# VectorE's order in the attention loop: first quad's low queries and maxima ahead of the normalisation two groups on

### Which function is being tuned?

```python
x = x + xattn0(layernorm(x), ctx, mask)     # additive mask, 16 heads of 32, 154 keys
x = x + ffn0(layernorm(x))                  # sparse gates: top 32 of 512 in and out
x = x + xattn1(layernorm(x), ctx, ctx)      # biases, no mask
x = x + moe(layernorm(x))                   # 8 experts, the best one per token
# attention, per head: softmax(q @ k.T / sqrt(32) + mask) @ v, then the heads @ wo
```

### Which lines change?

In each body, the low query and the maxima of quad 0 of group n are issued by VectorE behind the statistics of nn and ahead of its normalisation. Quads 1 and 2 stay behind the normalisation. Both attention layers run this code.

```diff
@@ -882,9 +882,13 @@
                     keep(g - 1)
                 if nn is not None:
                     stats(nn)
+                if more:
+                    low_queries(n, 0)
+                    maxima(n, 0)
+                if nn is not None:
                     normalise(nn)
                 if more:
-                    for q in range(3):
+                    for q in (1, 2):
                         low_queries(n, q)
                         maxima(n, q)
                 dve.wait_ge(sem("pv_done"), at(ATT, "pv_done", G, QUADS + 2))
```

### What did one profiled run look like?

The page is one execution under the profiler, slowest core; times in us unless marked ns, Lnnn a source line. Parts: engine busy times, 40 slices in busy tenths (PEclk is TensorE's granted clock), DMA queues, the critical chain, the costliest instruction groups (busy, mean ns, idle before and its releaser), DMA issues.

```text
span 2147.6 us, 25115 instructions
## 1 busy us (share of the span) xinstructions
PE 1886.0 (88%) x6814; PEld 920.4 (43%) x6815; DVE 1248.0 (58%) x2669; ACT 739.0 (34%) x1406; POOL 627.5 (29%) x588
## 2 busy tenths in 40 slices
PE   5699999899997669999997689999999996779997
PEld 3344444444442424444444344444444443534443
DVE  5656666765661689999987535444544234634433
ACT  3153344334333755555453232233222321311110
POOL 2043334324324116666666211011101001511111
PEclk8799999999998669999999889999999998589999
DMA  5100100100000893000001000000000004532220
GB/s 164 36 30 7 36 29 6 36 17 1 15 10 1 271 378 116 0 0 0 0 0 44 0 1 1 1 0 1 1 0 0 1 0 180 199 97 76 79 80 32
DMA packets 57211, 104.51 MB, mean 49 GB/s; under 512 B 14382, under 2 KB 18478, under 8 KB 55216
## 3 DMA queue, kind: packets, MB, share of 16 engines
q1 hardware_dynamic: 51456, 86.75, 12.3%
q0 software_dynamic: 5680, 16.85, 2.0%
HBM read 51.60 MB, written 53.82 MB: 49 GB/s over the span
## 4 chain that ended last, share of the span: by engine, by line
PE 64%; DVE 13%; issue 11%; POOL 6%; ACT 4%; DMA 0%; DVEq 0%; ACTq 0%; POOLq 0%; SPq 0%
PE bank L520 9%; PE bank L626 8%; PE bank L1512 6%; PE bank L1528 4%; DVE mtmp L829 3%; PE bank L1087 3%; PE bank L598 3%; PE bank L603 3%; PE bank L601 2%; PE bank L567 2%; PE bank L604 2%; PE bank L1105 2%; PE bank L1071 2%; PE bank L537 2%; PE bank L573 1%
## 5 line engine op out<-in xcount | busy, mean ns | idle before, releaser
L520 PE MATMUL bank<-xnT,wq 128*128 128x512 f32 x512 | 249.5, 622 | 4.3 <-ACT xnT L690 1.5
L338 POOL TENSOR_TENSOR probs<-probs,mk_a 128x512 f32<-128x512 f32 x128 | 162.7, 1298 | 266.3 <-ACT probs L712 266.2
L626 PE MATMUL bank<-wo,attnT 128*128 128x512 f32 x512 | 226.2, 595 | 0.0
L360 POOL TENSOR_TENSOR rcl<-rc,rch 128x256 fp32r<-128x256 f32 x32 | 23.3, 728 | 435.4 <-ACT rch L774 435.4
L520 PEld LDWEIGHTS bank<-xnT,wq 128*128 128x128 f32 x512 | 93.8, 195 | 120.8 <-issue 114.2
L626 PEld LDWEIGHTS bank<-wo,attnT 128*128 128x128 f32 x512 | 97.1, 192 | 110.9 <-issue 105.7
L1512 PE MATMUL bank<-w_in,mxT 128*128 x312 | 142.6, 600 | 2.2 <-DVE mxT L1578 2.2
L712 ACT ACTIVATE probs<-bank 128x512 f32<-128x512 f32 x160 | 88.3, 596 | 135.3 <-PE bank L573 100.4
L714 ACT ACTIVATE probs<-bank 128x512 f32<-128x512 f32 x160 | 87.7, 597 | 131.2 <-PE bank L573 104.1
L1245 DVE MATCH_REPLACE8 Wk<-m,Wk 128x512 f32<-128x512 f32 x192 | 128.4, 677 | 0.0
L534 PE MATMUL bank<-kh,qh 128*128 128x512 f32 x256 | 87.5, 453 | 45.3 <-DVE ql L805 26.8
(11 more groups left out here) (247 smaller groups left out, 3620.9 us busy)
## 6 DMA issues: line engine op xcount, KB each, us to landing
sorted_tokens<-pad_row SPq DMA_DIRECT2D x3, 8514.0 KB, 49.0
x_res<-sorted_tokens SPq DMA_DIRECT2D x39, 258.0 KB, 2.7
sorted_tokens<-pad_row SPq DMA_DIRECT2D x1, 8772.0 KB, 57.5
x_res<-in_x SPq DMA_DIRECT2D x8, 1024.0 KB, 5.6
w_in<-in_w_in SPq DMA_DIRECT2D x8, 1024.0 KB, 15.0
w_down<-in_w_down SPq DMA_DIRECT2D x8, 512.0 KB, 15.2
mk_t<-in_mask SPq DMA_DIRECT2D x8, 308.0 KB, 3.0
wk<-in_wk SPq DMA_DIRECT2D x2, 1024.0 KB, 8.3
```

Source lines behind the costliest of these rows:

```text
L338: pool.tensor_tensor(pr[:, u % 10, :], pr[:, u % 10, :], (mk_a if j < 4 else mk_b)[:], ALU.add)\
L520: mm = pe.matmul(qm(u)[:], wq[:, c, P * q:P * q + P], xnT[:, c, :], start=(c == 0), stop=(c == C - 1), skip_group_check=True)
L626: mm = pe.matmul(out_bank(t)[:], attnT[:, q, P * t:P * t + P], wo[:, q, :], start=(q == 0), stop=(q == QUADS - 1))
```

### How fast was the old version?

| what | value |
|---|---|
| time, median of 3 (lowest to highest) | 2146.01 us (2145.92 to 2149.24) |
| the profiled execution's own time / its span | 2149.79 us / 2147.6 us |
| busy: PE, DVE, ACT, POOL | 88%, 58%, 34%, 29% of the span |
| chain that ended last | PE 64%, DVE 13%, issue 11%, POOL 6%, ACT 4% |
| mean granted TensorE clock, whole span | 0.931 |
| first attention layer, steady bodies: busy of 70 us (480 to 550) | PE 64.50, DVE 41.97, ACT 29.75, POOL 28.12 |
| start of quad 3's low query in the bodies of groups 0 to 6, layer 0 | 158.37, 237.22, 315.40, 391.70, 469.45, 547.56, 619.75 us |
| the distances between them | 78.85, 78.18, 76.30, 77.75, 78.11, 72.19 us |
| start of quad 0's low query in the body of group 6 (no nn) | 579.39 us |
| PE's wait for the low query of quad 0, bodies 0 to 6, layer 0 | 0.48, 3.49, 3.48, 2.34, 3.49, 3.49, none |
| PE's wait for low queries in layer 1, 1220 to 1660 us | 3.3 us, once |
| layer 1, around 1472 us: normalisation, then idle before quad 0's low query | 1.92 us, then 2.42 us idle for the rounded query of ACT |
| five mask adds and five reductions of quad 0 in one body | 427.22 to 433.89 us |

### What was expected?

TensorE was taken to bound the attention layers, busy 64.50 of 70 us in layer 0's steady bodies. The sum was 2146 - 28.6 + 3, or 2120 us, expected between 2113 and 2132.

### What happened to the run time?

Run time went down by 1.4%.

The changed kernel takes 2114.19 us (2113.15 to 2116.3), the one before 2145.97 us. The medians are 31.8 us apart; the ratio over all executions is 0.9857, 95% interval 0.9842 to 0.9872. The forecast was 2120 us, between 2113 and 2132.

The account below looks back on a forecast made before the run.

Parts of the forecast that it names:

- TensorE's wait for quad 0's low query goes, and the slow clock behind it: Layer 0's steady bodies: waits up to 3.5 us, 17.3 us in the layer, and the 0.64 of 2.4 GHz clock after go.
- The change helps because the low query starts earlier and frees the bank: Layer 0, quad 0: low query starts when ACT delivers the rounded query, freeing the bank for TensorE's fifth unit; work unchanged.
- The last body, which has no normalisation, shows what the others would take: Layer 0, body 6: its 72.19 us prices the others; bodies 1 to 5 exceed it by 28.2 us, body 0 adds 0.4.
- 3 us are given back, because the moved normalisation ends after quad 1's rounded query is ready: Layer 0: normalisation of up to 5.85 us ends at 13.3 us, quad 1's query comes at 12.5; 0.5 us in six bodies.
- A wait that only moves to quad 1, the way to the slower side: Layer 0: quad 1's bank freed over 2.5 us late, clock falls again, 2152 us; chance of slower 0.02.
- Layer 1 brings nothing: Layer 1's steady bodies: 2.42 us of idle time between the two and no such wait, so nothing is counted.

### Why was the prediction right, and which of its terms were off?

**The main cause.** In layer 0, TensorE stood before the fifth unit of quad 0 (the first four heads of the next group) in six of the seven bodies that start a group, up to 3.49 us at a time. That unit needs a bank of the ring which VectorE's low query frees, and VectorE came to the low query only after a normalisation (5.86 us in body 4) that had itself waited for GpSimd (3.82 us). With the change the waits for low queries fell from 17.3 to 0.6 us. After the long ones TensorE had run at the lower clock; those stretches went too. Over the bodies 1 to 6 of layer 0 the same 1706 matmul records were busy 18.1 us less and the idle time was 14.6 us less, together the 32.7 us that this stretch is shorter. With the new order in layer 0 alone the kernel took 2112.57 us, beside 2145.65 us before.

Not all of the clock's share is explained by the waits. Before, the clock was at its lower level for near 41 us of these bodies (summed over windows of 1 us). Some 10 us of that lay near 160, 318 and 550 us, where no wait just ahead was longer than 0.9 us. The one near 550 us is in body 6, whose time went from 72.19 to 71.20 us; at 1 us each, an estimate from that body, the three are about 3 us of the gain. Why the clock fell there, and no longer did with the change, is open.

**TensorE's wait for quad 0's low query goes, and the slow clock behind it: right.** That the clock costs as much again as the wait was shown by putting one of the four normalised tiles behind the maxima: the waits fell by 6.6 us, the part of layer 0 that holds the normalisations by 13.25 us. The Trainium skill, TensorE: Matmul & The Clock Gate, section "What's actually happening", has a gate with the levels 1.2 and 2.4 GHz that falls back after idling. Behind the long waits the traces agree: the granted clock was 0.50 from 505 to 511 us, right behind a wait of 3.49 us in the kernel before, and 1.00 in every steady body of the kernel after. For the three places without a long wait they show no such cause.

**The change helps because the low query starts earlier and frees the bank: right, but the low query alone is not enough.** With the low query alone ahead of the normalisation, and quad 0's maxima left behind it, the kernel took 2154.16 us, 8.5 us more than before: TensorE waited 3.8 us for the first mask add instead. With VectorE's order untouched and GpSimd's reciprocal deviation ahead of its mask adds the kernel took 2121.51 us, 24.1 of the full change's 31.8 us: what counts is when the banks come free, and VectorE's order is one way to it.

**The last body, which has no normalisation, shows what the others would take: the right method, at a price set a little too high.** The prediction took its 72.19 us from quad 3 to quad 3 as the price of an undisturbed body and so a gain of 28.2 us in the five bodies before it. With the change the five take 71.20 to 71.59 us and gained 31.7 us, and the last body itself went from 72.19 to 71.20. Its clock had not been undisturbed: from 549.5 to 552.5 us TensorE ran at the lower clock. This is the kernel before, after quad 3 of body 5 (windows):

```profile
548.00:549.50 1.50, 1.29 (x7) 0.94 0.00 0
549.50:551.00 1.50, 1.50 (x5) 0.50 0.00 0
551.00:552.50 1.50, 1.50 (x4) 0.50 0.00 0
552.50:554.00 1.50, 1.50 (x6) 0.92 0.00 0
```

A window of the granted clock over that body, 0.89 in its first 15 us, would have said so.

**3 us are given back, because the moved normalisation ends after quad 1's rounded query is ready: wrong, it was nothing.** The prediction priced the normalisation at the 5.85 us that it took in its old place. In the new place it took 2.93 us and ended 2.13 us before quad 1's low query started. The old place lay almost wholly beside GpSimd's mask adds: it ran from 420.77 to 426.63 us, four mask adds from 420.71 to 426.35 us. In the new place only the last 1.55 us lay beside them. In the pipeline's start, where GpSimd was idle, and in layer 1, which has no mask adds, the same four instructions took 1.91 us. The Trainium skill, GPSIMD Engine Reference, section "Key points", states that GpSimd shares its SBUF interfaces with VectorE and that VectorE instructions in a two-port mode contend there; the three durations fit it, though no run here shows in which mode the normalisation ran.

The forecast gain was 25.6 us. With 3.5 us more in the five bodies, 1 us in the body without normalisation and no give-back it is 33.1 us; the two profiled spans differ by 33.5, the timed medians by 31.8. The two errors have the same sign, and the forecast of 2120 us was 5.8 us too slow.

**A wait that only moves to quad 1, the way to the slower side: it did not happen,** since the normalisation was short. The same mechanism one unit further down quad 0 is what the kernel with the low query alone showed.

**Layer 1 brings nothing: right.** Without the new order in layer 1 the kernel was no slower. What follows the low query of quad 3 in body 6 of layer 0, layer 1 in it, took 1527.3 us with the new order there and 1527.9 us before.

### What carries over to other kernels?

In a ring of banks, find the oldest release that TensorE needs and look at what stands in front of it in the releasing engine's order: work for a later group belongs behind the whole chain that frees the ring, not between its links. Price a TensorE wait with the matmuls that follow it at the lower clock; here that about doubled it (6.6 us less waiting, 13.25 us less time). When a body without the suspected work serves as the price, look at its clock first.

### What did the runs show of the hardware?

- Each of four waits of 2.08 us was followed by the lower clock, with a mean of 0.69 (twice) and 0.84 (twice) over the next 11 us, and waits of 0.6 to 0.9 us for a low query were not. In the kernel before, the clock also fell in three places (near 160, 318 and 550 us, for 3 to 4 us each) where no wait just ahead was longer than 0.9 us. In the kernel after, with the same short waits there, it did not fall. Long waits in the bodies ahead do not explain every case: with GpSimd's reciprocal deviation ahead of its mask adds the clock fell at 156 us as well, and there as in the kernel before, between the pipeline's start and that place no wait was longer than 0.9 us. Why it fell there was not tried.
- Four normalisations of 128x512 took 1.91 us with GpSimd idle, 2.93 us when only their end lay beside mask adds, and 3.81 and 5.86 us with more of them beside. The mask adds took 1.34 to 1.47 us apiece beside the normalisations of the kernel before and of the one with GpSimd's reciprocal deviation first, in their bodies 4, against a median of 1.28 us. Most of the slowdown fell on VectorE.
